# All gather stages of a deformable-convolution kernel written as short loops, with a relay on SyncE and a ring of 12 slots

**Profiler page.** One profiled execution on the slowest core, in us unless ns is written; L12 is line 12 of the kernel. 1 busy time (PEld: TensorE's weight loads), 2 busy tenths in 40 slices (PEclk: granted clock), 3 DMA queues, 4 the chain that ended last, 5 costly groups with the idle time before them and its releaser, 6 DMA issues. The chain is left out here.

```text
span 6556.8 us, 129046 instructions
## 1 busy us (share of the span) xinstructions
PE 5663.8 (86%) x40396; PEld 3968.4 (61%) x40396; DVE 4841.9 (74%) x12035; ACT 3476.8 (53%) x6657; POOL 1865.4 (28%) x2270
## 2 busy tenths in 40 slices
PE   5999989999777879878869999899996778798788
PEld 3777757776367634454437777577763676345544
DVE  4999979997322489669859999799973224896698
ACT  3888868887111145425548888688861111453254
POOL 0000000000177167337500000000001770673375
PEclk9999999999788889989989999999997878899899
DMA  2000000000233489669910000000002334896698
GB/s 68 3 3 3 3 22 3 4 3 13 58 106 105 127 328 409 254 220 410 367 49 3 3 3 3 22 3 4 3 16 61 105 106 121 341 409 242 231 410 358
DMA packets 369649, 819.82 MB, mean 125 GB/s; under 512 B 109347, under 2 KB 196710, under 8 KB 368387
## 3 DMA queue, kind: packets, MB, share of 16 engines
q0 software_dynamic: 193536, 679.59, 27.2%
q1 hardware_dynamic: 175874, 137.17, 7.5%
HBM read 709.75 MB, written 94.26 MB: 123 GB/s over the span
## 5 line engine op out<-in xcount | busy, mean ns | idle before, releaser
L1475 DVE TENSOR_SCALAR_CACHE_REDUCE arena<-ps 128x512 f32<-128x512 f32 x2048 | 1395.7, 682 | 89.4 <-DVEq L1474 86.6
L1495 DVE TENSOR_TENSOR arena<-ps,arena 128x512 f16<-128x512 f32 x2048 | 1405.3, 687 | 32.5 <-DVEq L1494 22.0
L750 PEld LDWEIGHTS ps<-arena 128*128 128x128 f16 x16384 | 1057.1, 97 | 553.4 <-issue 242.1
L620 POOL DMA_INDIRECT arena<-corners,arena x1152 | 1091.7, 948 | 982.3 <-POOLq L611 594.6
L1027 ACT ACTIVATE arena<-arena 128x1024 f32<-128x1024 f32 x1024 | 1175.5, 1148 | 323.9 <-ACTq L1025 323.9
L1034 ACT ACTIVATE arena<-ps 128x512 f16<-128x512 f32 x2048 | 1187.6, 592 | 235.1 <-ACTq L1033 222.3
L735 PE MATMUL ps<-arena 128*128 128x512 f16 x4096 | 1224.8, 381 | 84.7 <-PEq L733 76.3
L750 PE MATMUL ps<-arena 128*128 x16384 | 1249.3, 219 | 14.1 <-PEq L746 12.7
L764 PE MATMUL ps<-ident_s,arena 128*128 128x128 f32 x8192 | 1244.7, 274 | 0.3 <-issue 0.3
L1166 ACT ACTIVATE ps<-arena 128x256 f32<-128x256 f32 x1152 | 549.1, 478 | 1015.8 <-DMA arena<-corners,arena 984.0
L1644 DVE SCALAR_TENSOR_TENSOR ps<-arena,ps 128x256 f32<-128x256 f32 x2304 | 957.4, 483 | 131.6 <-DVEq L1638 82.9
(11 more groups left out here) (128 smaller groups left out, 4287.6 us busy)
## 6 DMA issues: line engine op xcount, KB each, us to landing
corners<-arena SPq DMA_DIRECT2D x256, 256.0 KB, 3.9
arena<-corners,arena POOLq DMA_INDIRECT x1728, 9.5
arena<-arena SPq DMA_DIRECT2D x192, 64.0 KB, 1.9
arena<-in_wd SPq DMA_DIRECT2D x4, 2304.0 KB, 8.3
X<-in_x SPq DMA_DIRECT2D x2, 4096.0 KB, 12.4
attn_scratch<-arena SPq DMA_DIRECT2D x256, 32.0 KB, 1.5
arena<-attn_scratch SPq DMA_DIRECT2D x16, 512.0 KB
corners<-arena SPq DMA_DIRECT2D x128, 64.0 KB, 2.2
```

The source lines that it names most:

```text
L620: pool.indirect_dma_start(G3[slot].rearrange("p a c -> p (a c)"), None, table256, bass.IndirectOffsetOnAxis(ap=IDX3[:, 4 * g + t, k:k + 1] ...
L750: last = mm(ps[:, 6 + p, 0:2 * D], part[:, g % 4, k * 128:(k + 1) * 128], V[:, bass.ds(j * NHEAD + 2 * pair + h, 1), :, :].rearrange("p o ...
L1475: v.tensor_scalar(S[p][:, g * CHUNK:(g + 1) * CHUNK], ps[:, g % 2, :], float(D) ** -0.5 / QK_SCALE ** 2, -3.0e38, ALU.mult, ALU.max, accum ...
L1495: v.tensor_tensor(P2[:, g % 4, :], ps[:, 2 + g % 4, :], P1[:, g % 4, :], ALU.subtract).then_inc(p2_ready, 1)
```

**Starting point.**

| what | value |
|---|---|
| median of three runs | 6561.75 us |
| profiled execution's own time | 6558.44 us |
| its span | 6556.8 us |
| mean granted TensorE clock | 0.933 |
| busy: PE, DVE, ACT, POOL | 86%, 74%, 53%, 28% |
| indirect DMAs | 1152 of 512 KB (block of two), 576 of 128 KB (bottleneck) |
| transfers of instructions (two queues) | 239 packets, 3.07 MB |

**Task.**

```python
def bilinear_gather(x, py, px):                 # x: B, C, H, W; py, px: B, 9, H, W
    y0, x0 = floor(py), floor(px)
    # four corners: x[:, :, y, x], zero outside, weighted with the bilinear factors
    return (gather(y0, x0) * (wy0 * wx0) + gather(y0, x0 + 1) * (wy0 * wx1)
            + gather(y0 + 1, x0) * (wy1 * wx0) + gather(y0 + 1, x0 + 1) * (wy1 * wx1))

def deform_conv(x, dw, pw, pwb, w, b):          # the block of two; C = 256
    off = conv1x1(depthwise7x7(x, dw), pw) + pwb            # B, 18, H, W
    sampled = bilinear_gather(x, yy + ky + off_y, xx + kx + off_x)   # 9 taps
    return einsum('bckhw,ock->bohw', sampled, w) + b

# the bottleneck, C = 64: the same, times a sigmoid mask per tap, then relu(bn2), 1x1 to 256, bn3, + x, relu
```

**Change tried.** The gather stages become loops of two tiles (bottleneck) or of three taps within a group (block of two). As a loop's instructions are fixed, semaphores are counted down by whoever waits on them; SyncE waits for VectorE's counts (`weighted`, `half_done`, `evicted`) and hands them on to TensorE, ScalarE and GpSimd. ScalarE copies the indices of a tile or tap to fixed buffers (`IS2`, `IS3`), from which GpSimd gathers, and the weights of a tap to `WS3`. The bottleneck has two gather buffers where it had three; in the block of two the ring has 12 slots where it had 16, `SAMP` and `ST` have three buffers where they had two, and the output accumulates in one pair of PSUM banks where it had two pairs. The weights and indices of the block of two are stored sorted by tap.

```diff
 FL2 = bot.f32(NT, O3)
 CO2 = bot.f32(NT, O3)
 W4_2 = bot.f32(NT, KK, 4)
-IDX2 = bot.f32(NT, KK, dt=I32)
-G2 = [bot.f32(KK, 4 * CB) for _ in range(3)]
+IDX2 = bot.f32(NT + 3, KK, dt=I32)
+IS2 = bot.f32(2, KK, dt=I32)
+G2 = [bot.f32(KK, 4 * CB) for _ in range(2)]
 PR2 = [bot.f32(4, KK * CB) for _ in range(2)]
...
 FR3 = dcn.f32(NT, O3)
-W4_3 = dcn.f32(NT, KK, 4)
-IDX3 = dcn.f32(NT, KK, dt=I32)
+FL3 = dcn.f32(NT, O3)
+TAPS = NCH * KK
+W4_3 = dcn.f32((TAPS + 1) * 16)
+IDX3 = dcn.f32((TAPS + 3) * 4, dt=I32)
+WS3 = dcn.f32(3, 16)
+IS3 = dcn.f32(3, 4, dt=I32)
...
-SAMP = [dcn.f32(4, C) for _ in range(2)]
-ST = [dcn.f32(CH, CHUNK) for _ in range(2)]
-NG = 16
+SAMP = [dcn.f32(4, C) for _ in range(3)]
+ST = [dcn.f32(CH, CHUNK) for _ in range(3)]
+NG = 12
...
 G3 = [(ring if i < in_hole else dcn).f32(4, C) for i in range(NG)]
...
+with sp.Fori(0, NT) as t:
+    sp.wait_ge(weighted, 1)
+    sp.sem_inc(weighted, -1)
+    sp.sem_inc(pr_ready, 1)
+    sp.sem_inc(g2_free, 1)
+sp.sem_inc(pr_ready, 1)
...
-if layer == 1:
-    for g in range(NCH):
-        for oh in range(CH):
-            sp.wait_ge(out_half, g * CH + oh + 1)
+def samples_done():
+    sp.wait_ge(half_done, 1)
+    sp.sem_inc(half_done, -1)
+    sp.sem_inc(acc_free, 1)
+    sp.sem_inc(samp_ready, 1)
+    sp.sem_inc(g_free, 2)
+def group_done(g):
+    for oh in range(CH):
+        sp.wait_ge(evicted, 1)
+        sp.sem_inc(evicted, -1)
+        sp.sem_inc(o_free, 1)
+        if layer == 1:
             sp.dma_start(out[bass.ds(b, 1), oh * 128:(oh + 1) * 128, chunk(g)]
                              .rearrange("o p n -> p (o n)"), OUT[:, oh, chunk(g)]).then_inc(fo_sent, 16)
+with sp.Fori(0, 2 * KK) as i:
+    samples_done()
+with sp.Fori(1, NCH) as g:
+    with sp.Fori(0, 4) as i:
+        samples_done()
+    group_done(g - 1)
+    with sp.Fori(4, 2 * KK) as i:
+        samples_done()
+sp.sem_inc(samp_ready, 2)
+group_done(NCH - 1)
+if layer == 1:
     sp.wait_ge(fo_sent, 16 * NCH * CH)
...
-sp.sem_inc(samp_ready, -4 * KK * NCH)
-sp.sem_inc(mm_done, -KK * NCH)
-sp.sem_inc(o_half, -NCH)
-sp.sem_inc(out_half, -CH * NCH)
...
-for t in range(NT):
-    if t >= 3:
-        pool.wait_ge(weighted, b * NT + t - 2)
-    for k in range(KK):
-        pool.indirect_dma_start(G2[t % 3][:, k, :], None, table64,
-                                bass.IndirectOffsetOnAxis(ap=IDX2[:, t, k:k + 1], axis=0)).then_inc(g2_ready[t % 3], 16)
+with pool.Fori(0, NT // 2) as t2:
+    for p in range(2):
+        pool.wait_ge(is_ready, 1)
+        pool.sem_inc(is_ready, -1)
+        pool.wait_ge(g2_free, 1)
+        pool.sem_inc(g2_free, -1)
+        for k in range(KK):
+            pool.indirect_dma_start(G2[p][:, k, :], None, table64,
+                                    bass.IndirectOffsetOnAxis(ap=IS2[:, p, k:k + 1], axis=0)).then_inc(g2_ready[p], 16)
+pool.wait_ge(is_ready, 3)
+pool.sem_inc(is_ready, -3)
...
-for g in range(NCH):
-    for k in range(KK):
+with pool.Fori(0, TAPS // 3) as i:
+    for k in range(3):
+        pool.wait_ge(is_ready, 1)
+        pool.sem_inc(is_ready, -1)
         for t in range(4):
-            j = g * KK + k
-            slot = 4 * (j % 4) + t
-            if j >= 4:
-                pool.wait_ge(samp_ready, 4 * (j - 4) + t + 1)
+            if t % 2 == 0:
+                pool.wait_ge(g_free, 2)
+                pool.sem_inc(g_free, -2)
             pool.indirect_dma_start(
-                G3[slot].rearrange("p a c -> p (a c)"), None, table256,
-                bass.IndirectOffsetOnAxis(ap=IDX3[:, 4 * g + t, k:k + 1], axis=0)).then_inc(g_ready[slot], 16)
+                G3[4 * k + t].rearrange("p a c -> p (a c)"), None, table256,
+                bass.IndirectOffsetOnAxis(ap=IS3[:, k, t:t + 1], axis=0)).then_inc(g_ready[k][t // 2], 16)
+pool.wait_ge(is_ready, 3)
+pool.sem_inc(is_ready, -3)
...
-def summed(t):
-    pe.wait_ge(weighted, b * NT + t + 1)
+def summed(p):
+    pe.wait_ge(pr_ready, 1)
+    pe.sem_inc(pr_ready, -1)
     for i in range(5):
         rows = 128 if i < 4 else CB
         for q in range(4):
-            last = mm(ps[0:rows, 6 * (t % 2) + i // 4, (i % 4) * 128:(i % 4 + 1) * 128],
-                      PR2[t % 2][:, q, i * 128:i * 128 + rows], ident_s[:, :],
+            last = mm(ps[0:rows, 6 * p + i // 4, (i % 4) * 128:(i % 4 + 1) * 128],
+                      PR2[p][:, q, i * 128:i * 128 + rows], ident_s[:, :],
                       start=(q == 0), stop=(q == 3))
     last.then_inc(smt_ps, 1)
-def mixed(t):
-    p = t % 2
+def mixed(p):
     pe.wait_ge(smt_ready, 2)
     pe.sem_inc(smt_ready, -2)
     for i in range(5):
...
     last.then_inc(e_ready, 1)
 summed(0)
-for t in range(1, NT):
-    summed(t)
-    mixed(t - 1)
-mixed(NT - 1)
+with pe.Fori(0, NT // 2) as t2:
+    for p in range(2):
+        summed(1 - p)
+        mixed(p)
+pe.wait_ge(smt_ready, 2)
+pe.sem_inc(smt_ready, -2)
...
-def transposes(j):
+def transposes(k):
     for t in range(4):
-        pe.wait_ge(samp_ready, 4 * j + t + 1)
+        if t % 2 == 0:
+            pe.wait_ge(samp_ready, 1)
+            pe.sem_inc(samp_ready, -1)
         for half in range(CH):
             last = tr(ps[:, 2 + half, t * 128:(t + 1) * 128],
-                      SAMP[j % 2][:, t, half * 128:(half + 1) * 128], ident_s[:, :])
+                      SAMP[k][:, t, half * 128:(half + 1) * 128], ident_s[:, :])
     last.then_inc(st_ps, 1)
-def tap(j):
-    g, k = divmod(j, KK)
-    if k == 0 and g >= 2:
-        pe.wait_ge(out_half, CH * (g - 1))
+def tap(k):
+    if k == 0:
+        pe.wait_ge(o_free, CH)
+        pe.sem_inc(o_free, -CH)
     for oh in range(CH):
         for half in range(CH):
-            last = mm(ps[:, 4 + 2 * (g % 2) + oh, :],
-                      WD[:, k, half, oh * 128:(oh + 1) * 128], ST[j % 2][:, half, :],
+            last = mm(ps[:, 6 + oh, :],
+                      WD[:, k, half, oh * 128:(oh + 1) * 128], ST[k % 3][:, half, :],
                       start=(k == 0 and half == 0), stop=(k == KK - 1 and half == CH - 1))
-        if k == KK - 1 and oh == 0:
-            last.then_inc(o_half, 1)
-    last.then_inc(mm_done, 1)
+        if k == KK - 1:
+            last.then_inc(o_ready, 1)
+    if k < KK - 1:
+        last.then_inc(st_free, 1)
 transposes(0)
-for j in range(1, KK * NCH):
-    pe.wait_ge(st_ready, CH)
-    pe.sem_inc(st_ready, -CH)
-    transposes(j)
-    tap(j - 1)
-pe.wait_ge(st_ready, CH)
-pe.sem_inc(st_ready, -CH)
-tap(KK * NCH - 1)
+with pe.Fori(0, NCH) as g:
+    for k in range(KK):
+        pe.wait_ge(st_ready, CH)
+        pe.sem_inc(st_ready, -CH)
+        transposes((k + 1) % 3)
+        tap(k)
...
-def staged2(t):
-    act.wait_ge(smt_ps, b * NT + t + 1)
-    af(SMT2[t % 2][:, 0:4, :].rearrange("p a b -> p (a b)"), ps[:, 6 * (t % 2), :],
+def staged2(t, p):
+    act.wait_ge(smt_ps, 1)
+    act.sem_inc(smt_ps, -1)
+    act.sem_inc(pr_free, 1)
+    af(SMT2[p][:, 0:4, :].rearrange("p a b -> p (a b)"), ps[:, 6 * p, :],
        ACT.Copy).then_inc(smt_ready, 1)
-    af(SMT2[t % 2][0:CB, 4, :], ps[0:CB, 6 * (t % 2) + 1, 0:128], ACT.Copy).then_inc(smt_ready, 1)
-staged2(0)
-for t in range(NT):
-    if t + 1 < NT:
-        staged2(t + 1)
-    act.wait_ge(d_ready, 1)
-    act.sem_inc(d_ready, -1)
-    af(H2[t % 2], ps[0:CB, 2, 0:128], ACT.Relu, scale=bnf[:, 2:3], bias=bnf[:, 3:4]).then_inc(h2_ready, 1)
+    af(SMT2[p][0:CB, 4, :], ps[0:CB, 6 * p + 1, 0:128], ACT.Copy).then_inc(smt_ready, 1)
+    af(IS2[:, p, :], IDX2[:, bass.ds(t + 2, 1), :].rearrange("p a k -> p (a k)"), ACT.Copy).then_inc(is_ready, 1)
+af(IS2.rearrange("p a k -> p (a k)"), IDX2[:, 0:2, :].rearrange("p a k -> p (a k)"), ACT.Copy).then_inc(is_ready, 2)
+staged2(0, 0)
+with act.Fori(0, NT // 2) as t2:
+    for p in range(2):
+        staged2(2 * t2 + p + 1, 1 - p)
+        act.wait_ge(d_ready, 1)
+        act.sem_inc(d_ready, -1)
+        af(H2[p], ps[0:CB, 2, 0:128], ACT.Relu, scale=bnf[:, 2:3], bias=bnf[:, 3:4]).then_inc(h2_ready, 1)
...
-def product(j, h):
-    g, k = divmod(j, KK)
-    if j > 0:
-        act.wait_ge(samp_ready, 4 * (j - 1) + 2 * h + 2)
-    for t in (2 * h, 2 * h + 1):
-        slot = 4 * (j % 4) + t
-        act.wait_ge(g_ready[slot], 16 * (((2 * b + layer) * KK * NCH + j) // 4 + 1))
-        af(ps[:, h, (t % 2) * C:(t % 2 + 1) * C], G3[slot][:, 0, :], ACT.Copy,
-               scale=W4_3[:, 4 * g + t, k, 0:1]).then_inc(prod_ready, 1)
-def staged(j):
+def weights(j, k):
+    af(WS3[:, k, :], W4_3[:, bass.ds(j * 16, 16)], ACT.Copy).then_inc(act_step, 1)
+def products(i, k):
+    act.wait_ge(act_step, 1)
+    act.sem_inc(act_step, -1)
+    for h in range(2):
+        act.wait_ge(acc_free, 1)
+        act.sem_inc(acc_free, -1)
+        act.wait_ge(g_ready[k][h], (i + 1 + (2 * b + layer) * (TAPS // 3)) * 32)
+        act.sem_inc(gathers_seen, 1)
+        for t in (2 * h, 2 * h + 1):
+            af(ps[:, h, (t % 2) * C:(t % 2 + 1) * C], G3[4 * k + t][:, 0, :], ACT.Copy,
+                   scale=WS3[:, k, 4 * t:4 * t + 1]).then_inc(prod_ready, 1)
```

(182 more changed lines are left out.)

**Estimate beforehand.** It took GpSimd's gather issue to bound the bottleneck and the DMA engines the block of two, where GpSimd would become the limit after the change. 6562 + 25 + 30 = 6617 us, between 6560 and 6700.

**Effect.** Run time went up by 0.92%.

The changed kernel takes 6620.55 us (median of 6 runs, 6617.63 to 6625.62) against 6562.02 us for the kernel before (6 runs): ratio 1.0092, 95% interval 1.0079 to 1.0105. It is slower by 58.5 us (the profiled execution's span by 58.9 us).

What follows compares the result with a forecast made beforehand.

Steps and rivals of the forecast that it cites:

- 25 us for the bottleneck: Bottleneck gather stage: the index copy after eviction lengthens the cycle by 0.4 us a tile, over 64 tiles about 25 us.
- 30 us for the block of two: Block of two: GpSimd becomes the limit, 0.1 us a tap slower than the transfers, over 288 taps about 30 us.
- 13.3 us from a tile's last gather to the first of the tile after next: Bottleneck: chain through weighting, sum, eviction and index copy; with 10.0 us for eight other issues, 23.3 us for two tiles.
- 0.4 was forecast: Bottleneck: added us a tile, from a two-tile cycle of 23.3 us where GpSimd alone needs 22.5.
- part of 0.3: Bottleneck chain: an estimated 0.3 us in all for SyncE and GpSimd's semaphores, beside 0.3 us for the copy.
- 0.2 to 0.3 us a tap: Block of two, GpSimd: addition for three semaphore updates a tap and a jump every three taps.
- the limit of this stage: Block of two: GpSimd would need 5.2 to 5.3 us a tap against 5.1 for the transfers.
- the strongest way to the other side: Semaphore steps hide in GpSimd's 0.30 us gaps, index copy in time, DMA engines freer: about 6550 us; chance of faster 0.10.
- Removed code transfers are worth a few us at most: Gain from fewer instruction transfers on the DMA engines: a few us at most, not counted in the sum.
- 12 slots in place of 16: Block of two: the shorter ring starves nothing; eight gathers stay queued when a slot is freed, some 10 us of transfers.
- room for its jump: Block of two: VectorE, at 92% busy, can take its loop jump without becoming the limit.

**Why the total came out as forecast while its terms did not.**

The forecast was 6617 us in a range of 6560 to 6700, and 6620.55 us was measured. The direction and the total held, but both terms of its sum were wrong, and that their errors cancelled was luck: 25 us for the bottleneck (its issues and its end) measured 80, and 30 us for the block of two measured minus 23.

**The main cause of the slowdown** is the bottleneck's index copy. GpSimd sets the pace there, at 1.25 us a gather and 11.27 us a tile, and the change let it wait for something that happens late: the indices of tile t+2 are copied only once tile t has been summed by TensorE and evicted by ScalarE. The forecast named this step and this chain. With the copy released by the end of the weighting instead, and nothing else changed, the kernel took 6546.7 us, 74 us less, and the issues of the stage fell from 390.7 and 390.0 to 359.2 and 359.0 us, what they take before the change.

**The step that failed there is the size: 13.3 us from a tile's last gather to the first of the tile after next.** Over the stage the chain is 14.5 us: two tiles take 24.5 us (twice 12.26), less 10.0 us for the other eight issues. Before they take 22.5 us, so the cost is 1.0 us a tile where 0.4 was forecast. The parts, for one tile of the changed kernel (last gather issued at 1877.94 us) and as a mean over image 1:

| part, us | forecast | this tile | mean |
|---|---|---|---|
| last issue to weighting | 2.8 | 2.9 | 2.9 |
| weighting | 2.55 | 2.56 | 2.56 |
| end of weighting to start of eviction, relay included | 6.6 and part of 0.3 | 8.0 | 7.2 (6.7 before) |
| eviction | 0.75 | 0.76 | 0.75 |
| index copy, from the end of the eviction to its own end | 0.3 | 0.1 | 0.1 |
| end of the copy to the first gather | part of 0.3 | 0.92 | 1.1 |

The largest error is the last line. A GpSimd that is really held by this wait needs 0.92 us from the copy's end to the gather, in 22 of the 30 tiles that have one, with two semaphore updates and a second wait, already met, on the way; in a run that nothing holds, such steps cost nothing. SyncE's relay adds 0.2 us, within the 0.3 us put down for it and GpSimd together: TensorE starts 0.25 us after the weighting's end, where it was 0.06 us. (The forecast puts the end of its sum at 1892.9 us; its rows give 1893.2, and nothing hangs on it, as the end of the eviction is right.)

The rest is TensorE's sum, whose length swings with the granted clock from tile to tile: from the weighting's end to the eviction's start the 32 tiles take 4.9 to 7.8 us before and 5.3 to 8.2 us after. The mean granted clock over the stage was 0.79 before, 0.77 in the changed kernel and 0.79 with the early copy, and the mean of that part 6.7, 7.2 and 7.0 us. So beside the relay some 0.2 us of it belong to the lower clock of the changed kernel itself, which no tile of the kernel before could show. Windows over single sums (busy us of PE, PEld, DVE, ACT, POOL with their instructions, then granted clock, DMA share and GB/s), first the changed kernel, then the one with the early copy, then the kernel before, where the window ends 0.3 us before the sum does:

```profile
1883.64:1891.20 7.56, 7.56 (x42) 7.44 (x43) 0.36 (x3) 0.00 (x0) 5.73 (x7) 0.62 0.37 105
```
```profile
1889.10:1895.50 6.40, 6.40 (x42) 6.28 (x43) 0.36 (x2) 0.21 (x1) 4.88 (x6) 0.73 0.37 108
```
```profile
1886.70:1892.90 6.20, 6.20 (x40) 6.08 (x40) 0.56 (x3) 0.00 (x0) 4.67 (x6) 0.72 0.37 108
```

At a mean granted clock of 0.62 of full speed, that is with more of the time at the lower of its two levels (1.2 of 2.4 GHz), the same 40 matmuls take 7.6 us; at 0.73 and 0.72 they take 6.5.

**What the forecast missed altogether** is the end of the stage, 18 of the bottleneck's 80 us: from the last issue to the closing relu 27.7 us pass in both images, where it was 17.1 and 20.4 us. Two things hold the relu up. The loop over tiles sums a 33rd tile, and the last tile's weights wait behind it, 7.6 us after those of the tile before. And GpSimd, which takes down the last counts of the index copies before it drains, is kept by the copy of that 33rd pass: its drain takes 5.94 us, and the relu starts 6.27 us after that copy's end, 3.8 us after VectorE has finished. Without the 33rd pass the kernel took 6605.1 us, 15.5 us less, with 19.8 and 19.7 us at the end of the stage; the last weights then follow after 2.9 us, and the last copy comes 8 us earlier. With the early copy and the pass still in it the end took 22.1 and 23.7 us, and the relu followed VectorE within 0.3 us. The two gains overlap, so they do not add up (74 and 15.5 us against a loss of 80). The code had both: the sum is called once before the loop and then once per tile in it, and GpSimd's wait for three leftover copies stands ahead of its drain.

**The block of two: the step that failed is "0.2 to 0.3 us a tap" for semaphore updates and a jump on GpSimd.** Twelve gathers with nine updates and a jump between them take 14.98 us in the changed kernel, 1.25 us each, the pace of the bottleneck's gathers before, which have none. The price had been read from two short operations of GpSimd with a wait on the first one's result between them. The same steps between two gathers fall into a gap of 0.30 us that is there anyway. So GpSimd did not become the limit of this stage. The forecast had named such hiding, and freer DMA engines, as the strongest way to the other side, and for this stage that is what happened.

**"Removed code transfers are worth a few us at most" was too small as well.** The stages of the block of two became shorter by 5.7 to 5.9 us each, 23.3 us in all. With the same kernel and only its loops in this stage written out, the kernel took 6644.2 us, 24 us more, and the stages 1552.3 us as before the change (1550.3). The transfers of instructions in layer 0 of image 1 fell from 26 to 4 with the loops and rose to 35 without them. That the loops make the gain is shown. That it comes about through these transfers, on DMA engines that are full all the time (share 1.03), is the likeliest reading, as the gathered bytes are the same, but it was not isolated from other effects of straight code on the engines that run it. The packets of those 26 transfers take 16.3 us in sum (2.1 us for the 4). Spread over 16 engines that is 1 us, so they would account for 6 us only if they held up single engines for which whole gathers wait; no run here tells. The Trainium skill, "Runtime: NRT & Kernel Launch", section "Instruction fetch mechanics", states that instructions are fetched by DMA in blocks of 16 KiB, that this is mostly hidden in straight code, and that a taken branch to a target outside the window of two pages stalls, which is one reason why kernels prefer unrolling. The trace shows 0.16 MB in 10 transfers on one queue, 16 KB each as the page has it, and 0.13 MB in 16 on another, 8 KB each. The preference for unrolling is not borne out in this stage: written out it costs 6 us a layer, and the jump of the short loop on GpSimd costs nothing that its timeline shows.

**What held:** two gather buffers in place of three (in the kernel before: 6558.5 against 6559.9 us) and 12 slots in place of 16 (6557.2 us) cost nothing, as the forecast took them; VectorE, which the forecast left room for its jump, has it at 94% busy; the DMA engines stay the limit of the block of two.

With the bottleneck put back to its old form and the rest of the change kept, the kernel took 6543.4 us, 0.24% less than before (interval 0.14% to 0.34%).

**What to carry to other kernels.**

When a buffer of control data (indices, offsets) is refilled by another engine, put the refill behind the event that frees it, not behind the next convenient step of that engine; in a chain that closes over two tiles each microsecond of lateness costs half a microsecond per tile. A loop that works one step ahead has one step too many at its end; look whether something waits behind it, an engine that must take its counts down before it drains among them. And check each term of a forecast in the trace even if the total fits, since two errors of some 55 us of opposite sign look like a hit.

**What the runs showed of the hardware that was not expected.**

- Semaphore updates, met waits and a loop's jump on GpSimd cost nothing between indirect DMAs: 1.25 us a gather with and without them. Where a wait really held, 0.92 us passed from the end of the releasing copy to the next gather, with two updates and a met wait between.
- GpSimd's drain at the end of the bottleneck's gather stage took 5.94 us in the changed kernel, although its last gather had been issued 21 us earlier, and as much with the early copy.
- Straight-line code has a price where the DMA engines are full: 6 us in a stage of 380 us, with 26 to 35 transfers of instructions in layer 0 of image 1, against 4 in the looped form; that the transfers are the way it comes about is not shown.
- The same 40 matmuls of the bottleneck's sum took 4.86, 6.45, 6.97 and 7.59 us at different places of the same kind of stage, at mean granted clocks of 1.00, 0.73, 0.68 and 0.62.
